# A graph kernel whose GpSimd waits for its reads of edge runs to land, two by two, in the counting stage

## What was changed

GpSimd now waits, before the third, fifth and seventh read of each chunk, until all earlier reads of the same chunk have landed. That is 3 waits for each of 59 chunks, 177 in all. The reads, their order, their buffers and everything on the other engines are the same.

```diff
                 if c >= STAGES:
                     pool.wait_ge(s_unpack, c - STAGES + 1)
                 for j in range(RUNS_PER_ITEM):
+                    if j and j % 2 == 0:
+                        pool.wait_ge(s_stage[c % STAGES], 16 * (c // STAGES * RUNS_PER_ITEM + j))
                     G.indirect_dma_start(out=stage[:, c % STAGES, j, :], out_offset=None, in_=edge_runs[:, :],
                                          in_offset=bass.IndirectOffsetOnAxis(ap=run_idx[:, c, j:j + 1], axis=0)).then_inc(s_stage[c % STAGES], 16)
```

## The computation

```python
def _graph_conv(x, src, dst, out_norm, in_norm, W, b):
    h = x * out_norm[:, None]
    agg = jax.ops.segment_sum(h[src], dst, num_segments=N_NODES)
    return (agg * in_norm[:, None]) @ W + b
# three times, each followed by elu; then
x = _layernorm(x + _L0_gnn_ref(...))
ea = edge_attr @ W_edge.T + b_edge
msg = jax.nn.relu(x[src] + ea)
agg = jax.ops.segment_sum(msg, dst, num_segments=x.shape[0])
h = (x + agg) @ W1.T + b1
h = jax.nn.relu(gamma * (h - mean) * rsqrt(var + BN_EPS) + beta)
x = _layernorm(x + h @ W2.T + b2)
```

## Where the time went without the edit

| | before |
|---|---|
| median of 3 runs | 5595.81 us (5594.24 to 5597.79) |
| profiled execution | 5590.07 us, span 5588.3 us |
| PE / DVE / ACT / POOL busy over the span | 89% / 77% / 42% / 70% |
| L1161, the reads that the diff touches | 472, 691.9 us busy, 1466 ns each |
| idle of POOL before L1161 | 438.9 us, of which 279.5 us until DVE's unpack (L1402) |

### One profiled run, no edit

How to read it: one execution, slowest core, us unless ns; L and a number is a source line. 1 busy time by engine, 2 the same in 40 slices (tenths; PEclk the granted TensorE clock), 3 DMA queues, 4 the chain that set the end, 5 groups by cost and what they waited for, 6 DMA issues and landing times.

```text
span 5588.3 us, 112684 instructions
## 1 busy us (share of the span) xinstructions
PE 4997.0 (89%) x40673; PEld 3064.8 (55%) x40674; DVE 4328.5 (77%) x13768; ACT 2324.3 (42%) x4161; POOL 3939.4 (70%) x3857
## 2 busy tenths in 40 slices
PE   7999999999879999999999999788888877777787
PEld 5566666667664555555555444455555544444455
DVE  7899988889996656656666422899999988888886
ACT  4888788888730000000001111444444433333344
POOL 6557677667633777777777777777777777777774
PEclk9999999999999999999999999999999999999997
DMA  5433244343316788788988987222222222222221
GB/s 212 177 125 125 105 150 156 134 155 131 119 40 236 284 286 284 264 287 283 278 266 289 295 294 274 47 45 46 45 46 45 44 43 43 43 42 43 43 45 40
DMA packets 451598, 826.01 MB, mean 148 GB/s; under 512 B 174627, under 2 KB 282065, under 8 KB 444337
## 3 DMA queue, kind: packets, MB, share of 16 engines
q1 hardware_dynamic: 318206, 714.51, 37.1%
q0 software_dynamic: 118272, 78.57, 7.2%
q10 hardware_dynamic: 14562, 25.66, 1.7%
HBM read 619.11 MB, written 199.23 MB: 146 GB/s over the span
## 4 chain that ended last, share of the span: by engine, by line
POOL 33%; PE 32%; issue 12%; DVE 6%; ACT 4%; DMA 0%; POOLq 0%; ACTq 0%; SPq 0%; DVEq 0%
POOL rows_f L1291 27%; PE banks L2557 21%; POOL sorted_recs L1256 5%; PE banks L2469 3%; ACT wide L2194 3%; PE banks L2432 2%; DVE rows_f L1624 2%; DVE rows_f L1629 1%; PE banks L2439 1%; PE banks L2520 1%; PE banks L2539 1%; DVE tmp L1624 1%; DVE tmp L1629 1%; PE banks L2495 1%; ACT agg_b L2167 0%
## 5 line engine op out<-in xcount | busy, mean ns | idle before, releaser
L1291 POOL DMA_INDIRECT rows_f<-table,src_key x1595 | 1527.7, 958 | 486.0 <-issue 486.0
L1256 POOL DMA_INDIRECT sorted_recs<-onehot,rows x1280 | 1234.7, 965 | 469.4 <-issue 382.9
L2194 ACT ACTIVATE wide<-banks 128x784 fp8e4<-128x784 f32 x1563 | 1207.2, 826 | 297.5 <-PE banks L2469 291.6
L2557 PE MATMUL banks<-wide,rows_f 128*128 128x512 fp8e4 (+1 forms) x4900 | 1119.5, 375 | 6.7 <-DMA wide<-counts 6.7
L1161 POOL DMA_INDIRECT onehot<-edge_runs_dram,rows_f x472 | 691.9, 1466 | 438.9 <-DVE onehot L1402 279.5
L2432 PE MATMUL banks<-wide,onehot 128*128 128x392 fp8e4 x3125 | 784.1, 331 | 0.2 <-ACT wide L2194 0.2
L2469 PE MATMUL banks<-rows_f 128*128 128x196 f16 (+2 forms) x5011 | 670.3, 256 | 74.0 <-DVE rows_f L1629 35.2
L1978 DVE TENSOR_SCALAR tmp<-iota_win,rows 128x512 f16<-128x512 f16 x2254 | 691.6, 375 | 0.0
L2557 PEld LDWEIGHTS banks<-wide,rows_f 128*128 128x128 f16 x4900 | 440.6, 98 | 384.2 <-DMA wide<-counts 6.8
L2469 PEld LDWEIGHTS banks<-rows_f 128*128 128x128 f16 x5011 | 476.9, 152 | 311.7 <-ACT wide L2194 225.9
L2645 PE MATMUL banks<-w_edge_blk,rows 80*128 80x320 f32 x638 | 258.6, 488 | 396.0 <-DVE rows_f L1957 386.3
(11 more groups left out here) (385 smaller groups left out, 8329.4 us busy)
## 6 DMA issues: line engine op xcount, KB each, us to landing
wide<-counts SPq DMA_DIRECT2D x504, 896.0 KB
counts<-wide SPq DMA_DIRECT2D x49, 3136.0 KB
rows_f<-table,src_key POOLq DMA_INDIRECT x1595
sorted_recs<-onehot,rows POOLq DMA_INDIRECT x1280
sorted_recs<-rows SPq DMA_DIRECT2D x31, 640.0 KB
rows<-attr_dram SPq DMA_DIRECT2D x319, 40.0 KB
agg_a<-attr_dram ACTq DMA_DIRECT2D x50, 250.0 KB
agg_b<-attr_dram ACTq DMA_DIRECT2D x50, 250.0 KB
```

Source lines behind the costliest of these rows:

```text
L1256: G.indirect_dma_start(out=sorted_recs[:, :], out_offset=bass.IndirectOffsetOnAxis(ap=keys_of(t, t + 1).bitcast(I32), axis=0), in_=taken[g ...
L1291: G.indirect_dma_start(out=g_rows[:, n % ROW_RING, k, :], out_offset=None, in_=table32[:, :], in_offset=bass.IndirectOffsetOnAxis(ap=src_k ...
L2194: A.activation(win_counts[o.half % 2][:, :, d0:d0 + o.quads * QUAD].rearrange("p b (q c) -> p b q c", c=QUAD), counted, ACT.Copy, scale=UN ...
L2557: last = M(acc_d[m % 2].rearrange("p (h d) -> p h d", h=2)[:, 0:h, :], layer_rows[n][:, block, :], pieces[:, PLACE[k], 0:h, c * HALF:(c + ...
```

## Timing with the edit

Slower: a run takes 2.2% more time than it did.

| | before | after |
|---|---|---|
| median of 8 runs each, side by side | 5594.83 us | 5713.62 us |
| ratio | | 1.0215 (95% interval 1.0201 to 1.0229) |
| span of the profiled execution | 5588.3 us | 5707.6 us |
| last read of edge runs starts | 1613.3 us | 1776.7 us |
| last instruction of the last unpack (L1402, after L1404) starts | 1666.7 us | 1780.6 us |

What follows compares the result with a forecast made beforehand. GpSimd was taken to run ahead of the path that sets the time; 4 to 5 us of new waits a chunk would be absorbed by idle time and lead, adding 0 to 3 us: 5597 us, range 5586 to 5613.

Steps and rivals of the forecast that it cites:

- what bounds the counting: In the counting, GpSimd runs ahead and waits 147.0 us for unpacks between 600 and 1400 us; VectorE never waits for a chunk.
- the slack pays first: In the counting, the new waits eat GpSimd's idle time, about 5 us a chunk; the rest comes from a 70 us lead.
- the size of a landing: At each new wait, 1.5 to 2 us from issue end to landing instead of 0.3 us; 240 to 300 us idling in all.
- its sentence on how it might be slower: Stores of counts load the DMA engines: a read takes 3.3 us over the old gap, about 5666 us; chance of slower 0.15.
- one mean for a stretch with two rates: From 600 to 1400 us, 28 chunks with about 5 us idle each and a 70 us lead; path loss 0 to 3 us.
- the start: The first chunks are tighter, with 5 to 12 us of room each, and might lose a few microseconds.

## Looking back

### Why the prediction was wrong

The prediction was 5597 us, no change; the kernel took 5713.62 us, 2.15% more.

**The main cause.** GpSimd reads the edge runs up to four chunks ahead of VectorE's unpacking. The 177 new waits cost it 500.4 us in which it does nothing. They take the place of 279.5 us that it had waited for unpacks anyway, of 42 us of gaps between instructions (131.4 before, 89.3 after) and of 15 us of another wait for VectorE (27.9 before, 13.1 after), which leaves 164 us more. Its last read came 163 us later; 49.5 us of that came out of its lead at the last chunk, and 114 us became lateness of the last unpack, of 119 us in all. What makes it decisive is the landing under load: with the stores of counts cut to a seventh and all waits kept, the landings cost 344.6 us and the kernel was only 11 us slower. With waits at the same places for reads that had long landed it took 5593.23 us against 5593.31, so the wait instructions have no price.

**Right: what bounds the counting, and that the slack pays first.** The prediction said that GpSimd waits for VectorE and has idle time and a lead to spend. With one wait a chunk it waited 206.6 us for landings and the ratio was 1.0002: the slack took it all.

**Wrong: the size of a landing.** The prediction read 1.5 to 2 us from the end of an issue to its landing off a quiet stretch at 57 us, and so 240 to 300 us of new idling. The quiet landing was sized well: the median wait is 1.72 us. But 37 of 177 waits are over 4 us, 245.0 of the 500.4 us, and the mean is 2.83. The wait that ended at 1718.34 us took 8.20 us, with the DMA engines busy from 1707 to 1715 us on a store of 3136 KB, which takes 10.9 us from issue to landing, 49 times in the counting. In the trace a store's transfer was under way in 32 of these 37 waits and in 8 of the other 140. The prediction held this in its sentence on how it might be slower, as 3.3 us a read over the gap of the kernel before and a time of 5666 us, with a chance of 0.15. Measured were 2.83 - 0.3 = 2.5 us, less than that, and the time was still worse, because of the next step.

The Trainium skill, "DMA: Bandwidth & Descriptors", section "Anatomy of one DMA — SWDGE (gpsimd) path", gives about 2.0 us as the fixed part of such a DMA; the median here, 1.72 us of wait after the instruction's end, agrees with that. The waits of 7 to 8 us beside the stores are far above it. The same page's "Rules for kernel authors" advise to issue a DMA early and wait on its semaphore late, so that the fixed cost overlaps. The trace agrees: eight reads with one wait by VectorE overlap their landings, and the change exposes three of them per chunk.

**Wrong: one mean for a stretch with two rates.** The prediction took GpSimd's idle time as 147.0 us over 28 chunks from 600 to 1400 us, about 5 us a chunk, beside a lead of 70 us, and so put the loss on the path at 0 to 3 us. The spacing of the unpacks is about 30 us up to 1233 us and then 17.1 us from 1256 to 1478 us, where eight reads take 15.3 us of GpSimd. There 1.8 us of idle time a chunk are left, and the lead that the kernel before keeps falls from 107 to 52 us. In the changed kernel the reads of chunks 37 to 50 took 85 us more than VectorE's pace, 14 us of lead remained to pay it, and 71 us were lost. Waits in these late chunks alone cost 31 us (interval 22 to 41), since the lead, 97 us at chunk 36, was still whole; waits in the early chunks alone cost 57 us; both together 119 us. The lead is one purse: what the early waits took was missing late.

**Right but small: the start.** The prediction gave the first chunks a few microseconds; the unpacks are 7 to 12 us late by chunk 2 and stay about 8 us late. With the small stores this is nearly the whole loss, 8.1 us at the last unpack of 11 us measured.

**A side path that looked like a cause.** ScalarE waited 14.6 us near chunk 22 for a store that SyncE issued late, and the unpacks jumped by 18 us there. SyncE's queue had waited for GpSimd's late writes of early records and had then spent 14.35 us on a load that the kernel before gets through 60 us earlier. With SyncE's loads no longer waiting for GpSimd the jumps vanished and the kernel still lost 116 us, and VectorE's waits for landings grew from 86.3 to 105.4 us: the pauses had let GpSimd catch up, and without them it was late elsewhere.

### What to carry to other kernels

An engine that runs ahead in a ring has two accounts, its idle time per buffer and its lead, and both must be read in the tightest stretch and not as a mean over stages: a small new cost is free until the lead is gone, and from then on what exceeds the idle time is lost for every buffer. A wait for a landing is to be priced with the DMA engines as loaded as they are where it stands, here 1.7 us in the median, and 6.6 us on average in the 37 long waits, nearly all beside a 3 MB store. And when a stall on another engine shows up together with the lateness, remove it before calling it a cause, as it may only move the time.

### What the runs showed of the hardware

After a long landing wait the first read's instruction can itself last long on GpSimd: 10.06 us at 1718.34, 13.53 us at 1594.84, where the longest in the kernel before is 3.53 us. The timeline of DVE beside the one at 1718.34:

```profile
1717.13 1.22 DVE L1626 TENSOR_TENSOR rows_f<-hid 128x2048 f16<-128x2048 f16 x1
1718.26 0.97 DVE L1631 TENSOR_TENSOR rows_f<-rows_f,tmp 128x1568 f16<-128x1568 f16 x1
...
1726.35 0.97 DVE L1631 TENSOR_TENSOR tmp<-rows_f,tmp 128x1568 f16<-128x1568 f16 x1
1727.23 0.22 DVE L1400 TENSOR_SCALAR onehot<-onehot 128x128 int32<-128x128 int32 x1
...
1728.16 1.22 DVE L1626 TENSOR_TENSOR rows_f<-hid 128x2048 f16<-128x2048 f16 x1
```

VectorE runs its f16 operations without a gap, and GpSimd's instruction ends (1728.40) only about when the short unpack operations have come between them. Beside the one at 1594.84 no unpack comes. VectorE runs out of work at 1607.55, and GpSimd's instruction ends at 1608.37:

```profile
1605.77 1.78 DVE L1631 TENSOR_TENSOR rows_f<-rows_f,tmp 128x3136 f16<-128x3136 f16 x1
1614.89 0.23 DVE L1400 TENSOR_SCALAR onehot<-onehot 128x128 int32<-128x128 int32 x1 [7.33 <-DMA onehot<-edge_runs_dram,rows_f]
```

So both end about when VectorE's row of f16 operations is broken. That VectorE's operations hold up GpSimd's instruction is in line with this, but no run here separated it, and why only some reads are hit stays open. In the sum over the kernel it does not show: all 472 reads together took 683.6 us of GpSimd, against 691.9 before. In its place it can: VectorE's idle 7.33 us above are at chunk 50, whose unpack is 7.4 us later against the kernel before than that of chunk 49. That is at most a small part of the 114 us.
